# Units of every fourth query row, another unit order in the last tile, and an earlier token load in the expert loop

## What was changed

A unit now holds every fourth row of a group of 32 (rows v, v+4, v+8, ... for unit v of the group) where it held 8 adjacent ones: the gather, the mask, the copy into `at2` and the table of first thresholds follow. All four units of the last group of a tile now reach into the last four score columns, so each has its tail product and copy, and the tail has 32 query columns. In tile 0, the last in the order, units 8 to 15 come ahead of units 0 to 7. The table of places for the side work is another one. In the expert phase the token load is issued ahead of the gate weights, into one of four buffers; `gated` has eight buffers instead of four, and the first five weighings come after the eighth block.

```diff
...
 TILE_ORDER = (3, 1, 2, 0)
-SEQ = [PER_TILE * t + u for t in TILE_ORDER for u in range(PER_TILE)]
+SEQ = [PER_TILE * t + u for t in TILE_ORDER for half in ((0, 1) if t else (1, 0)) for u in range(PER_BLOCK * half, PER_BLOCK * (half + 1))]
 PAIR = 2
...
         at2 = sb("at2", [P, TT, H1, RB])
-        tail = sb("tail", [P, H1, R8])
+        tail = sb("tail", [P, H1, GROUP * R8])
         gate, og = sb("gate", [P, NC, P]), sb("og", [P, NC, P])
...
             N, UNITS = STEPS * nb, SUBS * nb
-            OPEN = 7 - STEPS
+            OPEN = 2 - STEPS
             work, beside = {}, {}
...
                 now, before = STEPS * b, STEPS * (b - 1)
-                put(before, at((7, "B")), "xT", b)
-                put(before, at((9, "BB"), (11, "A"), (12, "AC"), (13, "C"), (14, "BC")), "ns", b)
-                put(before, at((15, "A")), "root", b)
-                put(before, at((20, "B"), (21, "BC"), (25, "A")), "kt", b)
-                put(before, at((18, "BC"), (20, "A"), (21, "A")), "qt", b)
-                put(before, at((23, "AB"), (24, "ABCC"), (25, "BB"), (26, "ABBC"), (27, "AB"), (28, "B"), (29, "A")), "qk3", b)
-                put(now, at((0, "B"), (1, "ABC"), (2, "ABC"), (3, "A")), "qk1", b)
-                put(now, at((4, "B"), (5, "AB"), (6, "B"), (7, "C")), "vx", b)
-                put(now, at((6, "C"), (8, "A"), (9, "A"), (10, "AB"), (11, "B"), (12, "B"), (13, "B")), "qk2", b)
-                put(now, at((15, "BC"), (16, "ABC"), (17, "AB"), (18, "A")), "qk0", b)
-                for o, places in enumerate((at((6, "A"), (7, "A")), at((14, "A"), (15, "A")), at((22, "BB")), at((30, "AB")))):
+                put(before, at((2, "C")), "xT", b)
+                put(before, at((10, "AA"), (11, "B"), (12, "B"), (13, "AC"), (14, "BC")), "ns", b)
+                put(before, at((16, "A")), "root", b)
+                put(before, at((19, "B"), (20, "C"), (22, "B"), (23, "B")), "kt", b)
+                put(before, at((18, "B"), (19, "A"), (20, "B"), (21, "B")), "qt", b)
+                put(before, at((23, "C"), (24, "ABBC"), (25, "AB"), (26, "AAB"), (27, "BBB"), (29, "ABB")), "qk3", b)
+                put(now, at((1, "ABC"), (2, "AB"), (3, "AB"), (4, "A")), "qk1", b)
+                put(now, at((4, "B"), (5, "ABC"), (7, "A")), "vx", b)
+                put(now, at((7, "B"), (8, "AB"), (9, "AB"), (11, "B"), (12, "A"), (13, "B")), "qk2", b)
+                put(now, at((14, "B"), (15, "B"), (16, "ABC"), (17, "ABC")), "qk0", b)
+                for o, places in enumerate((at((5, "C"), (6, "C")), at((15, "AA")), at((22, "AA")), at((29, "C"), (31, "A")))):
                     put(now, places, "g", b, o)
-                for o, s in enumerate((14, 22, 30, 38)):
+                for o, s in enumerate((14, 22, 29, 37)):
                     beside.setdefault(now + s, []).append(("wo", b, o))
...
+            def every(u):
+                at = GROUP * R8 * (u // GROUP)
+                return slice(at + u % GROUP, at + GROUP * R8, GROUP)
+
             def last_piece(n):
...
             def has_tail(s):
-                return SEQ[PAIR * s % SUBS] % PER_TILE == PER_TILE - PAIR
+                return SEQ[PAIR * s % SUBS] % PER_TILE >= PER_TILE - GROUP
...
                             sp.wait_ge(m_full, M.nth((before, last_piece(SEQ[before % SUBS]))))
-                        tile = dots[R8 * u:R8 * u + R8, SCORES_AT[t]:SCORES_AT[t] + H1 * wt].rearrange("p (g j) -> p g j", g=H1)
+                        tile = dots[every(u), SCORES_AT[t]:SCORES_AT[t] + H1 * wt].rearrange("p (g j) -> p g j", g=H1)
                         sp.dma_start(mixin[:, m % MIX_SLOTS, 0:wn], tile[:, :, 0:wn]).then_inc(mix_in[m % MIX_SLOTS], 16)
...
                     bank = a_bank(("tail", s))
-                    _, m, n = pair_of(s)[-1]
-                    j0 = P * (n // PER_TILE + 1)
-                    nc.tensor.matmul(bank[0:MEM, 0:P], attn[:, m % A_SLOTS, j0:j0 + MEM], wsc[:, m % A_SLOTS],
-                                     start=True, stop=True).then_inc(a_full, 1)
+                    for z, m, n in pair_of(s):
+                        j0 = P * (n // PER_TILE + 1)
+                        ins = nc.tensor.matmul(bank[0:MEM, P * z:P * z + P], attn[:, m % A_SLOTS, j0:j0 + MEM], wsc[:, m % A_SLOTS],
+                                               start=True, stop=True)
+                    ins.then_inc(a_full, 1)
...
                                 at = HD1 * (h % 2)
-                                ins = nc.tensor.matmul(bank[at:at + HD1, col + RB - R8:col + RB], vx[:, t + 1, HD1 * h:HD1 * h + HD1],
+                                ins = nc.tensor.matmul(bank[at:at + HD1, col + RB - GROUP * R8:col + RB], vx[:, t + 1, HD1 * h:HD1 * h + HD1],
                                                        tail[:, h, :], start=False, stop=True)
...
                         act.wait_ge(t_full, T.nth(m))
-                        nc.scalar.copy(at2[:, 0:t + 1, :, R8 * u:R8 * u + R8],
+                        nc.scalar.copy(at2[:, 0:t + 1, :, every(u)],
                                        banks_t[T.bank(m)][:, 0:P * (t + 1)].rearrange("p (k h i) -> p k h i", k=t + 1, h=H1)).then_inc(t_free, 1)
...
                         bank = filled(("tail", s))
-                        nc.scalar.copy(tail[0:MEM, :, :], bank[0:MEM, 0:P].rearrange("p (h i) -> p h i", h=H1)).then_inc(a_free, 1)
+                        for z, m, n in pair_of(s):
+                            ins = nc.scalar.copy(tail[0:MEM, :, every(n % GROUP)],
+                                                 bank[0:MEM, P * z:P * z + P].rearrange("p (h i) -> p h i", h=H1))
+                        ins.then_inc(a_free, 1)
...
         powers = sb("powers3", [P, TT])
-        X3 = 3
+        X3 = 4
         x3 = arena[:, M_N:M_N + X3 * TT * D].rearrange("p (x t d) -> p x t d", x=X3, t=TT)
...
         spread = sb("spread", [P, 2, MC, S])
-        silu1, gated = sb("silu1", [P, 2, S]), sb("gated", [P, 4, S])
+        silu1, gated = sb("silu1", [P, 2, S]), sb("gated", [P, MC, S])
         acts = sb("acts", [P, 2, MC + 1, S])
...
         LAG = 3
+        WEIGHED_AFTER = {}
+        for i in range(MC * B):
+            WEIGHED_AFTER.setdefault(min(max(i + LAG, MC - 1), MC * B), []).append(i)
         PART = MC // 2
...
-                weights_to_rows(0)
                 for b in range(B):
+                    if b + 2 < B:
+                        if b >= 2:
+                            sp.wait_ge(y_free, b - 1)
+                        sp.dma_start(x3[:, (b + 2) % X3], x3_d[b + 2].rearrange("p (t d) -> p t d", t=TT)).then_inc(x3_in[(b + 2) % X3], 16)
+                    if b == 0:
+                        weights_to_rows(0)
                     if b + 1 < B:
                         weights_to_rows(b + 1)
-                    if b + 2 < B:
-                        if b:
-                            sp.wait_ge(y_free, b)
-                        sp.dma_start(x3[:, (b + 2) % X3], x3_d[b + 2].rearrange("p (t d) -> p t d", t=TT)).then_inc(x3_in[(b + 2) % X3], 16)
                     if b:
...
                     dve.wait_ge(o_free, O.nth(("m3", b, k)))
-                    nc.vector.tensor_tensor(acts[:, b % 2, k], spread[:, b % 2, k], gated[:, i % 4], ALU.mult).then_inc(weighed, 1)
+                    nc.vector.tensor_tensor(acts[:, b % 2, k], spread[:, b % 2, k], gated[:, k], ALU.mult).then_inc(weighed, 1)
...
                         dve.wait_ge(a_free, A.nth(("m1", b, k)))
-                        if k < MC and MC * b + k >= 4:
-                            dve.wait_ge(weighed, MC * b + k - 3)
-                        dst = gated[:, (MC * b + k) % 4] if k < MC else acts[0:n, b % 2, k]
+                        if k < MC and b:
+                            dve.wait_ge(weighed, MC * (b - 1) + k + 1)
+                        dst = gated[:, k] if k < MC else acts[0:n, b % 2, k]
                         nc.vector.tensor_tensor(dst, bank[0:n, :], silu1[0:n, i % 2], ALU.mult).then_inc(o_free, 1)
-                        if k < MC and MC * b + k >= LAG:
-                            weigh(MC * b + k - LAG)
+                        if k < MC:
+                            for i in WEIGHED_AFTER.get(MC * b + k, []):
+                                weigh(i)
                         if b and k == YIELD_AFTER + 2:
...
                                 spread_out(b + 1)
-                for i in range(MC * B - LAG, MC * B):
+                for i in WEIGHED_AFTER[MC * B]:
                     weigh(i)
...
     mask_s = np.where(q[None, :] > q[:, None], LOW, 0.0)
-    mix = [np.where(np.arange(GROUP * R8)[None, :] > R8 * v + q[:, None] // H1, UNSEEN, 0.0) for v in range(GROUP)]
+    mix = [np.where(np.arange(GROUP * R8)[None, :] > GROUP * (q[:, None] // H1) + v, UNSEEN, 0.0) for v in range(GROUP)]
     return dict(first=[cos, sin, np.eye(P), sums], masks=[np.eye(P), mask_s, mask_s.T],
...
         for q in range(P):
-            seen = R8 * n + q // H1 + 1 + MEM
```

(1 more changed line is left out.)

## The computation

```python
# second attention
q, k = l2norm(x @ Wq), l2norm(x @ Wk)              # 16 heads x 64
k, v = cat([mem_k, k]), cat([mem_v, x @ Wv])       # 4 memory slots ahead of the 512 tokens
dots = einsum('bhid,bhjd->bhij', q, k) * 10
dots = einsum('hg,bgij->bhij', W_pre_th, dots)     # mix over heads
dots = where(causal, MASKED, dots)
vk = top_k(dots, 64)[..., -1:]
dots = where(dots < vk, MASKED, dots)
attn = einsum('hg,bgij->bhij', W_post_th, softmax(dots))
out = (attn @ v) * head_scale * sigmoid(x @ Wg + bg)
x = layernorm(x + out @ Wo)
# experts
probs = softmax(x @ gate_w.T); top_w, idx = top_k(probs, 4); top_w /= sum(top_w)
moe = sum over e of combine[:, e] * ((silu(x @ w1[e].T) * (x @ w3[e].T)) @ w2[e].T)
shared = (silu(x @ sw1.T) * (x @ sw3.T)) @ sw2.T
x = layernorm(x + moe + shared)
```

## Baseline

| | before |
|---|---|
| time, median of 3 (range) | 3411.63 us (3407.72 to 3423.08) |
| profiled execution, its own time | 3420.85 us |
| span of the profile | 3419.1 us |
| TensorE (PE) busy | 2810.0 us, 82% |
| VectorE (DVE) busy | 2311.3 us, 68% |
| ScalarE (ACT) busy | 2079.5 us, 61% |
| GpSimd (POOL) busy | 1231.4 us, 36% |
| TensorE's granted clock, whole span | 0.879 |

### One profiled run, no edit

The page is one execution under the profiler, slowest core; times in us unless marked ns, Lnnn a source line. Parts: engine busy times, 40 slices in busy tenths (PEclk is TensorE's granted clock), DMA queues, the critical chain, the costliest instruction groups (busy, mean ns, idle before and its releaser), DMA issues. The chain is left out here.

```text
span 3419.1 us, 59693 instructions
## 1 busy us (share of the span) xinstructions
PE 2810.0 (82%) x18820; PEld 1699.4 (50%) x18820; DVE 2311.3 (68%) x7708; ACT 2079.5 (61%) x5425; POOL 1231.4 (36%) x3658
## 2 busy tenths in 40 slices
PE   3778888888887788888888888888888888775887
PEld 1233333333343456556556555666565565653545
DVE  3444445544412797997997997996996996984444
ACT  0245555555534687786886886886886886762221
POOL 2111101110000464665564664664654655661000
PEclk6789998988897898998998998997997997987888
DMA  3111101100100321321222222222223123222232
GB/s 88 36 32 39 27 16 35 39 22 18 46 4 11 53 39 27 53 43 32 44 41 40 40 38 45 36 36 48 37 31 53 30 32 53 34 57 57 63 73 55
DMA packets 111296, 137.15 MB, mean 40 GB/s; under 512 B 20448, under 2 KB 90592, under 8 KB 110464
## 3 DMA queue, kind: packets, MB, share of 16 engines
q1 hardware_dynamic: 110976, 133.25, 20.9%
HBM read 47.62 MB, written 13.24 MB: 18 GB/s over the span
## 5 line engine op out<-in xcount | busy, mean ns | idle before, releaser
L1237 ACT ACTIVATE junk<-xs,thr 128x420 bf16<-128x420 f32 (+12 forms) x832 | 466.3, 571 | 88.9 <-POOL thr L953 88.2
L1066 PE MATMUL pm<-mixin,pre_b 128*128 128x258 f32 (+15 forms) x1088 | 393.4, 479 | 110.3 <-ACT xs L1230 79.9
L1079 PE MATMUL pt<-wsc,attn 128*128 128x128 f32 x2560 | 388.3, 304 | 93.6 <-POOL wsc L934 60.0
L1079 PEld LDWEIGHTS pt<-wsc,attn 128*128 128x128 f32 x2560 | 345.7, 211 | 190.1 <-POOL wsc L934 104.0
L615 DVE TENSOR_REDUCE row_max<-po 128x1 f32<-128x384 f32 (+3 forms) x352 | 209.4, 636 | 285.6 <-PE po L457 284.7
L1032 PE MATMUL pa<-kT,qT 64*128 64x258 f32 (+3 forms) x1280 | 319.1, 489 | 75.7 <-ACT arena L1199 72.7
L1356 DVE MAX8 best<-left 128x8 f32<-128x420 f32 (+12 forms) x832 | 368.2, 483 | 0.0
L1199 ACT ACTIVATE arena<-pa,nrm 128x258 f32<-128x258 f32 (+3 forms) x640 | 277.3, 485 | 128.6 <-PE pa L1032 124.6
L1066 PEld LDWEIGHTS pm<-mixin,pre_b 128*128 128x128 f32 x1088 | 189.4, 214 | 241.6 <-issue 185.7
L1386 DVE SCALAR_TENSOR_TENSOR attn<-xs,bound,ex 128x420 f32<-128x420 f32 (+14 forms) x480 | 226.2, 501 | 121.2 <-issue 66.4
L1256 ACT COPY at<-pt 128x128 f32<-128x128 f32 (+3 forms) x512 | 195.0, 441 | 150.5 <-PE po L1116 86.5
(11 more groups left out here) (235 smaller groups left out, 5988.1 us busy)
## 6 DMA issues: line engine op xcount, KB each, us to landing
spread<-gates_dram SPq DMA_DIRECT2D x32, 512.0 KB, 7.8
mixin<-arena SPq DMA_DIRECT2D x32, 258.0 KB
mixin<-arena SPq DMA_DIRECT2D x32, 242.0 KB
mixin<-arena SPq DMA_DIRECT2D x32, 226.0 KB
mixin<-arena SPq DMA_DIRECT2D x32, 210.0 KB
mixin<-arena SPq DMA_DIRECT2D x32, 194.0 KB
parts_dram<-parts SPq DMA_DIRECT2D x16, 384.0 KB, 4.1
q_stack<-parts_dram SPq DMA_DIRECT2D x96, 64.0 KB
```

The source lines that it names most:

```text
L1066: ins = nc.tensor.matmul(bank[:, 0:jn], pre_b[:, :], mixin[:, m % MIX_SLOTS, j0:j0 + jn], start=True, stop=not last)
L1079: ins = nc.tensor.matmul(bank[:, P * k:P * k + P], attn[:, m % A_SLOTS, P * k:P * k + P], wsc[:, m % A_SLOTS], start=True, stop=True)
L1237: ins = nc.scalar.activation(junk[:, z, 0:width(n)], xs[:, m % X_SLOTS, 0:width(n)], ACT.Sign, scale=-1.0, bias=thr[:, s % LIVE, z:z + 1], ...
```

## Expected

TensorE carries the expert loop apart from token waits; in the second attention VectorE is busiest (224.07 of 255 us), TensorE close (221.26). Sum: 3411.6 - 41 - 35 + 5, about 3341 us, range 3290 to 3390.

## Measured

New time over old: 0.9745, so faster.

The changed kernel takes 3328.99 us (median, 3324.31 to 3333.11) against 3416.74 us for the kernel before in the same comparison: ratio 0.9745, 95% interval 0.9715 to 0.9774, faster by 88 us. The prediction was 3341 us, with -41 us for the expert loop and -30 us for the second attention. In the two traced executions, which took 3420.85 and 3324.31 us, the stages differ by -63 and -25 us.

A forecast was written before the change was run, and what follows sets the result against it.

The forecast's parts named there:

- the six waits for the tokens go, 44.3 us, 2 us are gained and 5 come back, so -41 us: Expert loop: an earlier token load into a fourth buffer removes TensorE's six waits; first eight blocks may gain 2 us; -41 us.
- the upper half first lets selection run under the next batch's matmuls, 5 us a boundary, 35 us: Second attention, seven batch boundaries: dear upper half first recovers a quarter to a third of VectorE's 17 us idle; 35 us.
- rows four partitions apart may shorten the slot loads, for which I count nothing: Second attention, slot loads: reading rows four partitions apart may shorten them; nothing counted.
- tails and copies lie mostly beside the limit, 5 us together: Second attention: three more tail matmuls and small ScalarE copies per tile, tail products of 32 columns; cost 5 us together.
- way to end slower: Second attention: scores ahead of posting and ScalarE's copies, plus strided writes, lose 8 us a batch; about 3435 us; chance 0.06.
- The prediction's rival: Second attention: new table puts next-batch scores before posting and ScalarE's copies; 8 us a batch lost, about 3435 us; chance 0.06.

## Looking back

### Why the prediction was right, and where its steps were wrong

**The main cause is the token load.** Of the 88 us, some 63 us come from the expert loop. The token load put ahead of the gate weights into a fourth buffer, with nothing else changed, took the kernel to 0.9814 of the time before (0.9771 to 0.9857), which is 63 us. Its turn, 36.5 or 38.7 us before, fell to 27.15 us, the same as in the changed kernel. The eight `gated` buffers and the later weighings add nothing that shows: the expert phase is 240.4 us without them and 241.5 us with them.

**The step "the six waits for the tokens go, 44.3 us, 2 us are gained and 5 come back, so -41 us" had the right mechanism and was too small by 22 us.** Of the net 3 us set aside for waits that come back nothing was needed. The rest, 63.0 - 44.3 = 18.7 us, is a term that the sum did not have: after each wait TensorE ran its next matmuls at half clock, 1.2 of its 2.4 GHz (a stretch behind one wait shows a granted clock of 0.50), two of them in 1.71 us where they took 0.86 us a little later. Over six turns the loop gained 10.5 us a turn, 7.4 us of wait and 3.1 us that goes with the clock. With the load alone moved TensorE was busy 140 of 140 us at a granted clock of 1.00.

**The step "the upper half first lets selection run under the next batch's matmuls, 5 us a boundary, 35 us" failed for the kernel before, and its gain depended on the new rows.** Order and table put alone into the kernel before gave 0.9992 (0.9970 to 1.0014), no gain. Beside units of every fourth row, with the copies kept contiguous, they gave about 46 us by the ratios: 0.9994 under the old order and table, 0.9858 under the new, the gain of the expert loop taken out. Only a part of this can be what the step described. VectorE's idle stretch at a boundary went from 15.7 to 12.7 us of 32 at the one boundary read in each of these two kernels, some 3 us where 5 were forecast. TensorE's idle time ahead of the tail products, which the prediction did not count, went from 92.1 to 19.7 us. How the 46 us split between the two is not shown. Between the kernel before and the changed one the idle stretch shrank from 17.8 to 15.2 us.

**The step "rows four partitions apart may shorten the slot loads, for which I count nothing" left out a gain of 32 us.** The gather from every fourth partition, alone and with the rows of the output left in wrong places, took the kernel to 0.9907 (0.9876 to 0.9939). The idle time that its readers spent on it fell from 71.0 to 10.3 us, and the DMA share of the stage from 0.25 to 0.14 for the same bytes. The Trainium skill, in "SBUF — State Buffer", section "Door 1: The DMA port swizzle", says that bits 4 to 2 of the partition number, with bit 6, pick the DMA port. By that rule eight adjacent partitions reach two ports and eight partitions four apart reach eight; this case's runs agree, though they count no ports.

**The step "tails and copies lie mostly beside the limit, 5 us together" was wrong in size.** Under the old order and table the four tails a tile cost about 30 us (0.9994 against 0.9907). The strided writes were named by the prediction only in its way to end slower, without a price of their own. Writing every fourth float raised ScalarE's copies into `at2` from 441 to 759 ns, from 195 to 332 us of ScalarE's time. Under the old order and table these writes cost about 116 us of the kernel's time (1.0335 with them, 0.9994 without). In the changed kernel they still cost 25 us: made contiguous they brought it from 0.9745 to 0.9672.

**The prediction's rival, copies of ScalarE that come late because the new table puts scores in front of them, had the culprit reversed.** The rows alone, under the old table, were 114 us slower than before. The new order and table together brought about 138 us of that back, the order alone 0.6%, which is not clear of noise, and the table alone 1.3%. Why the two need each other is not settled. The runs show that they do, and that TensorE's idle time for ScalarE's copies of the scores, ahead of the tail products, is 96.8 us with the rows alone, 81.7 us with the order added, 49.5 us with the table added and 21.7 us with both.

**That the sum came out close owes something to luck.** The second attention was put at -30 us net and gave about -24 us by the ratios, but as other terms: -32 us for the gather, +30 us for the tails, -46 us for order and table, +25 us for the strided writes (rounded). The expert loop was short by 22 us, so the gain was 88 us where 71 were forecast. The 3329 us lie inside the range of 3290 to 3390 us mainly by the one well founded term, the waits for the tokens.

### What to carry to other kernels

Price a wait on a loop's critical engine as its length plus what runs at the lower clock behind it, read from the windows just after it. When a row layout changes, cost both ends of it: here the same stride that made the gather cheaper, worth 32 us, made ScalarE's writes 1.7 times as long. A schedule table is priced against the durations it is laid for: order and table that gained nothing in the old kernel were together worth 46 us beside the new rows with contiguous copies, and 138 us with strided ones.

### What the runs showed of the hardware that was not expected

- A ScalarE copy from PSUM to 128 partitions of SBUF in fp32 with a step of four elements on the write took 759 ns on average against 441 ns, at most 1220 ns against 626 ns; the copy on four partitions took 427 ns against 250 ns. The Trainium skill, in "SBUF — State Buffer", section "Door 1: The DMA port swizzle", gives SBUF lines of 16 bytes and says that each access that crosses to a new line pays a penalty. A step of four fp32 elements does that on every element, and these runs agree, with a factor of 1.7; no other step was run.
- DMAs that each read eight partitions of SBUF took much less of the DMA engines' time when the eight lay four apart: the share of the stage, its other transfers included, was 0.14 against 0.25, with the bytes the same.
